# Turning the router and LoRA rows token-major with transposes and an add, in a cross-attention and MoLE feed-forward kernel

## The chip, the cores and the metric

The kernel runs on one Trainium2 chip, on its 8 cores, with the same program on each and no exchange between them. The metric is the device time in microseconds of the slowest core. In the text PE is TensorE, DVE is VectorE, ACT is ScalarE, POOL is GpSimd, SP is the engine that issues the DMAs, and PEld is TensorE's weight load.

## The reference

A batch of 4 sequences of 2048 tokens with 512 features goes through one layer: cross-attention to 154 context tokens (16 heads), then a feed-forward block in which both linear layers are a mixture of LoRA experts. Cut to what matters:

```python
x = x + _L0_xattn_ref(_layernorm(x), ctx_1024, ctx_1024, mask, Wq, Wk, Wv, Wo)
x = x + _L0_ffn_ref(_layernorm(x), W1, b1, A1, B1, R1, W2, b2, A2, B2, R2)

def _mole(x, W, b, A, Bm, Rw):                      # E = 3 experts of rank R = 8
    gates = jax.nn.softmax(jnp.einsum('bsd,de->bse', x, Rw), axis=-1)
    base = jnp.einsum('bsd,dh->bsh', x, W) + b
    z = jnp.einsum('bsd,edr->ebsr', x, A)
    zg = z * jnp.transpose(gates, (2, 0, 1))[..., None]
    return base + SCALING * jnp.einsum('ebsr,erh->bsh', zg, Bm)
h = relu(_mole(x, W1, b1, A1, B1, R1))              # 512 -> 2048
return _mole(h, W2, b2, A2, B2, R2)                 # 2048 -> 512
```

The 24 numbers z and the 3 router logits of each token are what the change is about.

## The kernel before

Each core has 1024 tokens, in two tiles of 512 (TILES), each of four sub-tiles of 128 (SUB). All the work is written out by hand, engine by engine, and semaphores order it; PE's order comes from a table (PLAN, TAIL) for the attention and from plain loops for the feed-forward part. To keep float32 accuracy a product is made of three products of a high and a low part (PARTS), both in the fast format fp32r: HI is a rounded copy, LO what is left.

The feed-forward part of tile t: `f1` makes a block of 128 hidden features (12 products of 512 columns, line 636), `f1_lora` adds LoRA and bias (line 644), ACT and DVE take the ReLU's HI and LO, `z2` adds the block to the router and LoRA rows of the second layer (line 655), `f2` adds it to the four output banks (12 products, line 673), and `lora2` ends these (line 680). `z1` makes the router and LoRA rows of the first layer from the normed input (line 603).

Both `z1` and `z2` leave their rows feature-major in one bank of PSUM: the 28 columns of `ar` (24 LoRA, 3 router, 1 spare) stand in it twice, as HI in rows 0 to 27 and as LO in rows 32 to 59, of 66 rows (ARW) in all, and the true row is the sum of both. The router needs them token-major. This is done four times, n = 1 to 4: layer 1 of tile 0 (n = 1), layer 1 of tile 1 (2), layer 2 of tile 0 (3), layer 2 of tile 1 (4). Each time:

- ACT copies the rows to SBUF (`copy_z`, line 917, recorded as line 785): `z_rows`.
- PE turns them (`turn_z`, line 611): for each sub-tile one float32 product of 128 columns of `z_rows` with `sum_parts`, a 64 x 28 matrix with ones at (i, i) and (32 + i, i). So one product turns and adds the halves. In the trace each of the four is two passes.
- DVE runs the router (`route`, lines 1195 to 1219): a copy of z out of PSUM, maximum, difference, (ACT: exponential, line 921), sum, reciprocal, gate, gated z, and the HI and LO rows `zs`. Each operation waits for the one before it by the count `gate_step`. A route waits for PE's `zs` turn of the route before it.
- PE turns `zs` back (`turn_zs`, line 618, four transposes with `ident`), waiting for the last step of the route. ACT copies the result to `zsT` (`copy_zs`), which `f1_lora` or `lora2` read.

PE has other work between these steps, in a fixed order. Around n = 1 it is four products of `f1`, turn 1, the last transposes of the attention (lines 497, 500), 14 products of `f1`, 15 of the attention (line 573), and the turn of `zs`. Between the tiles, the order is:

```python
f2(t, FC - 1, 0, 1); z1(t + 1); f2(t, FC - 1, 1, 3); turn_z(n1)      # n1 = 2
f2(t, FC - 1, 3, SUB); f1(t + 1, 0, 0, 3); turn_z(n2)                # n2 = 3
f1(t + 1, 0, 3, 6); turn_zs(n1); f1(t + 1, 0, 6, 12); f1_lora(t + 1, 0)
f1(t + 1, 1, 0, 4); turn_zs(n2); f1(t + 1, 1, 4, 12)
```

At the end turn 4 is followed by 15 products of `f2` and the turn of `zs`. The weights Wf of blocks 3 and up ("late" weights) are loaded by SP in four DMAs when the last output projection of the attention is done, and ACT, DVE and POOL split them.

Of the kernel before, what the change touches and what calls it, by code (L numbers as in the profile page):

```python
# [13 lines left out]
F32 = mybir.dt.float32  # L14
# [3 lines left out]
ALU = mybir.AluOpType  # L18
# [3 lines left out]
P = 128  # L22
# [14 lines left out]
TILE = 512  # L37
SUB = TILE // P
# [5 lines left out]
AR = ER + E + 1  # L44
Q = 32
ARW = 2 * Q + 2
# [11 lines left out]
def raw(ap):  # L58

    return ap.bitcast(F32)  # L60
# [155 lines left out]
def build(nc, xT, x, ctx, mask, Wq, Wk, Wv, Wo, Wf, AR12, Bb, out):  # L216
    with ExitStack() as stack:
        def sem(name):
            return stack.enter_context(nc.semaphore(name))
# [4 lines left out]
        mem = Memory(nc)  # L224
        ident = mem.place("ident", [P, P], F32)
        mean_of = mem.place("mean_of", [P, P], F32)
        sum_parts = mem.place("sum_parts", [2 * Q, AR], F32)
        minus_half = mem.place("minus_half", [P, 1], F32)
        stats = mem.place("stats", [P, 6], F32)
        moments = mem.place("moments", [P, 2 * TILES, SUB, 2], F32)  # L230
# [18 lines left out]
        xn_at = mem.at  # L249
        xn = mem.place("xn", [P, SUB, D], F32)  # L250
        zsT0 = mem.place("zsT0", [STACK, TILE], F32R)
        z_rows = mem.place("z_rows", [2 * Q, TILE], F32)
        zs = mem.place("zs", [P, SUB, 3, Q], F32R)
        z = mem.place("z", [P, SUB, AR], F32)
        zg = mem.place("zg", [P, SUB, ER], F32)
# [78 lines left out]
        def bank_of(a):  # L334
            return (*two, pv_bank)[turns[a][0]]
# [4 lines left out]
        def z_bank(n):  # L340
            if n == 1:
                return bank_of(("Z", 0))
            return two[0] if n == 2 else two[1]
# [7 lines left out]
        constants = sem("constants")  # L351
# [3 lines left out]
        ident_step = sem("ident_step")  # L355
# [15 lines left out]
        z_copied, z_turned = sem("z_copied"), sem("z_turned")  # L371
        gate_step, gate_exp = sem("gate_step"), sem("gate_exp")
        zs_full, zs_copied = sem("zs_full"), sem("zs_copied")
        y2_full, y2_added = sem("y2_full"), sem("y2_added")
        stored = sem("stored")
        GATE_STEPS = 9
        ATT_VARS = TILES * SUB


# [21 lines left out]
        def subs(t, s):  # L401
            return t * SUB + s + 1
# [17 lines left out]
        with nc.Block() as block:  # L420
# [51 lines left out]
            def _(pe):  # L472
# [134 lines left out]
                def turn_z(n):  # L607

                    pe.wait_ge(z_copied, n)
                    for s in range(SUB):  # L610
                        last = pe.matmul(z_bank(n)[:, s * AR:(s + 1) * AR], z_rows[:, s * P:(s + 1) * P],  # L611
                                         sum_parts[:, :], start=True, stop=True)
                    last.then_inc(z_turned, 1)

                def turn_zs(n):
                    pe.wait_ge(gate_step, n * GATE_STEPS)
                    for s in range(SUB):
                        last = pe.transpose(z_bank(n)[0:STACK, s * P:(s + 1) * P],
                                            raw(zs[:, s, :, :]).rearrange("p a b -> p (a b)"), ident[:, :])
                    last.then_inc(zs_full, 1)  # L620
# [162 lines left out]
            def _(act):  # L783
                def copy(place, source):
                    return nc.scalar.activation(place, source, ACT.Copy)  # L785
# [124 lines left out]
                def copy_z(n):  # L910
                    if n <= TILES:
                        act.wait_ge(z1_full, n)
                    else:
                        act.wait_ge(z2_full, n - TILES)
                    if n > 1:
                        act.wait_ge(z_turned, n - 1)
                    copy(z_rows[:, :], z_bank(n)[0:2 * Q, :]).then_inc(z_copied, 1)

                def gate_exps(n):
                    act.wait_ge(gate_step, n * GATE_STEPS - (GATE_STEPS - 3))  # L920
                    nc.scalar.activation(g_exp[:, :, :], g_exp[:, :, :], ACT.Exp).then_inc(gate_exp, 1)

                def copy_zs(n):
# [68 lines left out]
            def _(dve):  # L992
# [188 lines left out]
                def route(n):  # L1181

                    done = (n - 1) * GATE_STEPS

                    def after(k):
                        dve.wait_ge(gate_step, done + k)

                    logits = z[:, :, ER:ER + E]
                    if n == 1:

                        dve.wait_ge(zeros, 4)
                    else:
                        dve.wait_ge(zs_full, n - 1)
                    dve.wait_ge(z_turned, n)
                    nc.vector.tensor_copy(z[:, :, :].rearrange("p s c -> p (s c)"),
                                          z_bank(n)[:, 0:SUB * AR]).then_inc(gate_step, 1)
                    after(1)
                    nc.vector.tensor_reduce(g_top[:, :], logits, AX.X, ALU.max).then_inc(gate_step, 1)
                    after(2)
                    nc.vector.tensor_tensor(g_exp[:, :, :], logits, g_top[:, :].unsqueeze(2).to_broadcast([P, SUB, E]),  # L1200
                                            ALU.subtract).then_inc(gate_step, 1)
                    dve.wait_ge(gate_exp, n)
                    nc.vector.tensor_reduce(g_sum[:, :], g_exp[:, :, :], AX.X, ALU.add).then_inc(gate_step, 1)
                    after(4)
                    nc.vector.reciprocal(g_inv[:, :], g_sum[:, :]).then_inc(gate_step, 1)
                    after(5)
                    nc.vector.scalar_tensor_tensor(out=gate[:, :, :], in0=g_exp[:, :, :], scalar=1.0 / R,
                                                   in1=g_inv[:, :].unsqueeze(2).to_broadcast([P, SUB, E]),
                                                   op0=ALU.mult, op1=ALU.mult).then_inc(gate_step, 1)
                    after(6)  # L1210
                    nc.vector.tensor_tensor(zg[:, :, :].rearrange("p s (e r) -> p s e r", e=E),
                                            z[:, :, 0:ER].rearrange("p s (e r) -> p s e r", e=E),
                                            gate[:, :, :].unsqueeze(3).to_broadcast([P, SUB, E, R]),
                                            ALU.mult).then_inc(gate_step, 1)
                    after(7)
                    nc.vector.tensor_copy(zs[:, :, 0:2, 0:ER],
                                          zg[:, :, :].unsqueeze(2).to_broadcast([P, SUB, 2, ER])).then_inc(gate_step, 1)
                    after(8)
                    nc.vector.tensor_tensor(zs[:, :, 2, 0:ER], zg[:, :, :], raw(zs[:, :, 0, 0:ER]),
                                            ALU.subtract).then_inc(gate_step, 1)  # L1220

# [67 lines left out]
            def _(pool):  # L1289
                def power(i, s, n):  # L1290

                    pool.wait_ge(var_done, n)
                    nc.gpsimd.tensor_tensor(rstd[:, i, s:s + 1], var_eps[:, i, s:s + 1], minus_half[:, :], ALU.pow).then_inc(rstd_done, 1)  # L1293
# [43 lines left out]
                def normalise(u):  # L1337
                    pool.wait_ge(inv_done, u + 1)
                    if u >= RING:
# [10 lines left out]
                nc.gpsimd.memset(mean_of[:, :], 1.0 / D).then_inc(constants, 1)  # L1350
                nc.gpsimd.memset(minus_half[:, :], -0.5)
                nc.gpsimd.memset(ident[:, :], 0.0).then_inc(ident_step, 1)
                nc.gpsimd.memset(sum_parts[:, :], 0.0).then_inc(ident_step, 1)
                pool.wait_ge(ident_step, 2)
                nc.gpsimd.affine_select(out=ident[:, :], in_=ident[:, :], compare_op=ALU.not_equal, fill=1.0,
                                        base=0, pattern=[[-1, P]], channel_multiplier=1).then_inc(constants, 1)
                nc.gpsimd.affine_select(out=sum_parts[:, :], in_=sum_parts[:, :], compare_op=ALU.not_equal,
                                        fill=1.0, base=0, pattern=[[-1, AR]], channel_multiplier=1).then_inc(ident_step, 1)
                pool.wait_ge(ident_step, 3)
                nc.gpsimd.affine_select(out=sum_parts[:, :], in_=sum_parts[:, :], compare_op=ALU.not_equal,  # L1360
                                        fill=1.0, base=-Q, pattern=[[-1, AR]], channel_multiplier=1).then_inc(constants, 1)

                nc.gpsimd.memset(normed[:, :, :], 0.0).then_inc(zeros, 1)
                nc.gpsimd.memset(raw(keys[:, G // 2:G, :, :, :]), 0.0).then_inc(keys_zeroed, 1)
# [6 lines left out]
                for u in range(ALL_UNITS):  # L1371
                    for a in POWERS.get(u, ()):
                        if a[0] == "stats":
                            power(a[1], a[2], subs(a[1], a[2]))
                        else:
                            prepare(a)
                    normalise(u)
                    for a in POOL.get(u, ()):
                        prepare(a, u)
                    if u == 12:  # L1380
                        pool.wait_ge(wlo["lora"], LORA)
                        nc.gpsimd.memset(raw(zs[:, :, :, :]), 0.0).then_inc(ident_step, 1)
                        pool.wait_ge(ident_step, 4)
                        nc.gpsimd.memset(raw(zs[:, :, 0:2, ER:ER + 1]), 1.0).then_inc(zeros, 1)
                for t in range(1, TILES):
                    for s in range(SUB):
# [62 lines left out]
```

## Time and profile before

| | |
|---|---|
| time, median of 3 runs | 380.74 us (380.2 to 381.15) |
| span of the profiled execution, slowest core (4) | 377.8 us |
| spans of the other cores | 372.2 to 377.4 us |
| PE busy in the span | 358.2 us, 95% |
| DVE, ACT, POOL busy | 186.3, 158.8, 98.3 us |
| granted TensorE clock, dies 0 and 1 | 0.985 and 0.990 of full speed |

The profiled execution is known by its span, from the first to the last instruction; what lies around it is counted in the time but not in the span. The profile is that of the slowest core. Up to about 139 us it is attention, in which all engines and the loads share the path; behind that it is the feed-forward part with the end of the attention. In a timeline a row can merge several instructions of one kind (x8): its start is that of the first. A product's recorded end lies well behind the next one's start, so the pace of PE is read from the starts of rows.

### The profile page before, as it was taken

Reading aid. Unit: us, or ns where it says so; the run is one execution under the profiler, and the core shown is the slowest. Engines: PE = TensorE matmul, PEld = TensorE weight load, DVE = VectorE, ACT = ScalarE, POOL = GpSimd, SP = SyncE. Lnnn points to the kernel's source line nnn. Section 1 sums busy time; section 2 is a strip of 40 time slices with the busy share of each in tenths; the row PEclk is TensorE's granted clock in tenths of the full one; section 3 lists DMA queues with packets and bytes.
Section 4 is the critical chain, followed back from the end, with each engine's and each line's share of the span. In section 5 each row is a group of like instructions: output and inputs, shape, how many; then the busy total and the mean of one; then the engine's idle time right before and its main releaser. Section 6 shows DMA issues by size and latency. Waiting matters only on the chain.

```text
span 377.8 us, 4918 instructions; the slowest of 8 cores (372.2 to 377.8 us)
## 1 busy us (share of the span) xinstructions
PE 358.2 (95%) x1690; PEld 288.5 (76%) x1690; DVE 186.3 (49%) x563; ACT 158.8 (42%) x457; POOL 98.3 (26%) x122
## 2 busy tenths in 40 slices
PE   7688898889999999999999999999999999999995
PEld 7566677667888877887878777877788778777774
DVE  4579998799887994424352523223431010101023
ACT  3647987989887797302232222222211010101010
POOL 9245767649657466000000000000000000000000
PEclk9988999899999999999999999999999999999998
DMA  7996205400003013007940000000030000000002
GB/s 127 287 304 136 54 10 180 155 0 2 1 3 105 8 23 147 0 0 212 333 180 0 0 3 0 0 2 0 0 113 0 0 2 0 0 2 0 0 2 111
DMA packets 12472, 23.61 MB, mean 62 GB/s; under 512 B 960, under 2 KB 3520, under 8 KB 11968
## 3 DMA queue, kind: packets, MB, share of 16 engines
q1 hardware_dynamic: 12448, 23.30, 20.6%
q8 instruction: 14, 0.23, 0.2%
q14 instruction: 10, 0.08, 0.1%
HBM read 20.25 MB, written 2.10 MB: 59 GB/s over the span
## 4 chain that ended last, share of the span: by engine, by line
PE 78%; DVE 11%; DMA 5%; SPq 2%; issue 2%; POOL 2%; DVEq 0%; ACT 0%; ACTq 0%
PE bank L636 24%; PE bank L673 23%; PE bank L573 16%; DVE probs L1147 4%; PE bank L655 4%; DMA wq_raw<-Wq 3%; PE bank L487 2%; PE bank L644 2%; PE bank L497 2%; DMA xT_raw<-xT 2%; DVE pT L995 1%; PE bank L551 1%; SPq L428 1%; DVE wq L995 1%; PE bank L611 1%
## 5 line engine op out<-in xcount | busy, mean ns | idle before, releaser
L1177 DVE SCALAR_TENSOR_TENSOR hid_pair<-bank,hid_pair 128x512 fp32r<-128x512 f32 x30 | 20.7, 691 | 123.8 <-ACT hid_pair L929 123.8
L929 ACT ACTIVATE hid_pair<-bank 128x512 fp32r<-128x512 f32 x30 | 17.8, 598 | 146.1 <-PE bank L644 146.1
L636 PE MATMUL bank<-xnT,wf_late 128*128 128x512 f32 x312 | 76.9, 394 | 0.0
L673 PE MATMUL bank<-wf_late,hid_pair 128*128 128x512 f32 x288 | 70.7, 392 | 0.0
L636 PEld LDWEIGHTS bank<-xnT,wf_late 128*128 128x128 f32 x312 | 58.5, 187 | 15.3
L673 PEld LDWEIGHTS bank<-wf_late,hid_pair 128*128 128x128 f32 x288 | 53.9, 188 | 12.1
L888 ACT ACTIVATE probs<-probs,neg_top 128x154 f32<-128x154 f32 x128 | 52.5, 415 | 7.5 <-DVE neg_top L1147 7.2
L1147 DVE CUSTOM_DVE_ANT_0 probs<-bank,bias,rstd 128x154 f32<-128x154 f32 x128 | 40.7, 374 | 9.9 <-PE bank L487 8.1
L1343 POOL TENSOR_TENSOR normed<-probs,inv_total 128x512 f32<-128x512 f32 x32 | 33.4, 1043 | 36.0 <-DVE inv_total L1156 34.0
L487 PE MATMUL bank<-keys,qT 128*128 128x308 f32 x128 | 27.5, 326 | 3.7 <-DVE neg_top L1147 1.9
L1293 POOL TENSOR_TENSOR rstd<-var_eps,minus_half 128x1 f32<-128x1 f32 x16 | 10.3, 645 | 79.3 <-DVE var_eps L1066 64.6
L487 PEld LDWEIGHTS bank<-keys,qT 128*128 128x128 f32 x128 | 20.7, 191 | 11.0 <-DVE neg_top L1147 6.7
L573 PE MATMUL bank<-xnT,wq 128*128 128x512 f32 x96 | 26.1, 421 | 2.6 <-DVE wq L995 1.5
L573 PE MATMUL bank<-pT,vals 128*128 128x512 f32 x96 | 26.5, 420 | 0.8 <-DVE pT L995 0.8
L888 ACT ACTIVATION_READ_ACCUMULATOR probs<-probs,neg_top 128x1 f32 x128 | 24.5, 191 | 0.0
L573 PEld LDWEIGHTS bank<-xnT,wq 128*128 128x128 f32 x96 | 18.5, 200 | 7.2 <-issue 3.2
L995 DVE TENSOR_TENSOR pT<-bank,pT 128x512 fp32r<-128x512 f32 x32 | 21.9, 683 | 2.7 <-ACT pT L785 2.5
L573 PE MATMUL bank<-wo,oT 128*128 128x512 f32 x96 | 23.0, 394 | 0.0
L573 PEld LDWEIGHTS bank<-pT,vals 128*128 128x128 f32 x96 | 18.1, 198 | 4.9 <-DVE pT L995 1.4
L573 PEld LDWEIGHTS bank<-wo,oT 128*128 128x128 f32 x96 | 17.7, 188 | 3.6
L785 ACT ACTIVATE pT<-bank 128x512 fp32r<-128x512 f32 x32 | 19.0, 594 | 2.9 <-PE bank L500 2.7
L497 PE MATMUL bank<-ident,normed 128*128 128x128 f32 x128 | 19.2, 272 | 0.0
(125 smaller groups left out, 498.5 us busy)
## 6 DMA issues: line engine op xcount, KB each, us to landing
wf_late_raw<-Wf SPq DMA_DIRECT2D x2, 2048.0 KB, 20.4
out<-xrow SPq DMA_DIRECT2D x8, 256.0 KB, 2.2
wf_late_raw<-Wf SPq DMA_DIRECT2D x1, 1536.0 KB, 12.3
xT_raw<-xT SPq DMA_DIRECT2D x4, 256.0 KB, 10.6
xrow<-x SPq DMA_DIRECT2D x4, 256.0 KB, 13.1
wv_raw<-Wv SPq DMA_DIRECT2D x1, 1024.0 KB, 18.0
xT_raw<-xT SPq DMA_DIRECT2D x1, 1024.0 KB, 6.9
wo_raw<-Wo SPq DMA_DIRECT2D x1, 1024.0 KB, 9.9
```

The costliest lines, as they stand in the source:

```text
L487: last = pe.matmul(score_bank[p][:, 0:PAIR], qT[:, g % 2, p, s * P:(s + 1) * P], keys[:, g, p, j, :], start=(j == HI), stop=(j == LO))
L497: pe.transpose(p_bank[u % 2][:, h * P:(h + 1) * P], normed[:, u % RING, h * P:(h + 1) * P], ident[:, :])
L573: last = pe.matmul(place[:, 0:cols], *pairs[n], start=(n == 0), stop=(n == len(pairs) - 1))
L636: pe.matmul(f1_bank[j % 2][:, :], wf(j, 0, i)[:, c * P:(c + 1) * P], xnT[:, k, c, :], start=(n == 0), stop=False)
L673: pe.matmul(y_bank[s][:, :], hid(j, i)[:, s * P:(s + 1) * P], wf(j, 1, k), start=(j == 0 and (i, k) == PARTS[0]), stop=False)
L785: return nc.scalar.activation(place, source, ACT.Copy)
L888: last = nc.scalar.activation(own, own, ACT.Exp, bias=neg_top[:, u % DEPTH, h:h + 1], scale=-1.0, accum_out=total[:, u % DEPTH, h:h + 1])
L929: nc.scalar.activation(hid(j, HI), f1_bank[j % 2][:, :], ACT.Relu).then_inc(h_hi, 1)
L995: return nc.vector.tensor_tensor(place, whole, raw(high), ALU.subtract)
L1147: last = nc.vector.tensor_tensor_reduce(out=probs[:, u % DEPTH, h, :], in0=score_bank[h // 2][:, cols], in1=bias[:, t, s, :], scale=rstd[: ...
L1177: nc.vector.scalar_tensor_tensor(out=hid(j, LO), in0=f1_bank[j % 2][:, :], scalar=0.0, in1=raw(hid(j, HI)), op0=ALU.max, op1=ALU.subtract) ...
L1343: nc.gpsimd.tensor_tensor(own[:, 0:HG * P].rearrange("p (h k) -> p h k", h=HG), probs[:, u % DEPTH, :, 0:P], inv.to_broadcast([P, HG, P]), ...
```

## The change

The matrix `sum_parts` goes, with a memset and two other instructions on POOL that made it. `z_rows` has all 66 rows of the bank in place of 64. `turn_z` makes four transposes of 66 x 128 with a 66 x 66 corner of `ident`, each one instruction, into 264 columns of the bank in place of 112. HI and LO parts of a token's rows then stand side by side, at columns 0 to 27 and 32 to 59 of each 66. DVE copies the LO part out (in place of the sum), and adds the HI part from PSUM to it: one more operation in each route, with a wait for the copy. The route has 10 steps, not 9, and the counts that others wait for follow. No instruction changes its place among the others.

```diff
-        sum_parts = mem.place("sum_parts", [2 * Q, AR], F32)
...
-        z_rows = mem.place("z_rows", [2 * Q, TILE], F32)
+        z_rows = mem.place("z_rows", [ARW, TILE], F32)
...
-        GATE_STEPS = 9
+        GATE_STEPS = 10
...
                     pe.wait_ge(z_copied, n)
                     for s in range(SUB):
-                        last = pe.matmul(z_bank(n)[:, s * AR:(s + 1) * AR], z_rows[:, s * P:(s + 1) * P],
-                                         sum_parts[:, :], start=True, stop=True)
+                        last = pe.transpose(z_bank(n)[:, s * ARW:(s + 1) * ARW], z_rows[:, s * P:(s + 1) * P],
+                                            ident[0:ARW, 0:ARW])
                     last.then_inc(z_turned, 1)
...
-                    copy(z_rows[:, :], z_bank(n)[0:2 * Q, :]).then_inc(z_copied, 1)
+                    copy(z_rows[:, :], z_bank(n)[0:ARW, :]).then_inc(z_copied, 1)
...
                 def gate_exps(n):
-                    act.wait_ge(gate_step, n * GATE_STEPS - (GATE_STEPS - 3))
+                    act.wait_ge(gate_step, (n - 1) * GATE_STEPS + 4)
...
                     dve.wait_ge(z_turned, n)
-                    nc.vector.tensor_copy(z[:, :, :].rearrange("p s c -> p (s c)"),
-                                          z_bank(n)[:, 0:SUB * AR]).then_inc(gate_step, 1)
+                    turned = z_bank(n)[:, 0:SUB * ARW].rearrange("p (s c) -> p s c", s=SUB)
+                    nc.vector.tensor_copy(z[:, :, :], turned[:, :, Q:Q + AR]).then_inc(gate_step, 1)
                     after(1)
+                    nc.vector.tensor_tensor(z[:, :, :], turned[:, :, 0:AR], z[:, :, :], ALU.add).then_inc(gate_step, 1)
+                    after(2)
                     nc.vector.tensor_reduce(g_top[:, :], logits, AX.X, ALU.max).then_inc(gate_step, 1)
...
                 nc.gpsimd.memset(ident[:, :], 0.0).then_inc(ident_step, 1)
-                nc.gpsimd.memset(sum_parts[:, :], 0.0).then_inc(ident_step, 1)
...
-                nc.gpsimd.affine_select(out=sum_parts[:, :], in_=sum_parts[:, :], compare_op=ALU.not_equal,
-                                        fill=1.0, base=0, pattern=[[-1, AR]], channel_multiplier=1).then_inc(ident_step, 1)
-                pool.wait_ge(ident_step, 3)
-                nc.gpsimd.affine_select(out=sum_parts[:, :], in_=sum_parts[:, :], compare_op=ALU.not_equal,
-                                        fill=1.0, base=-Q, pattern=[[-1, AR]], channel_multiplier=1).then_inc(constants, 1)
```

## Rows read from the trace of the kernel before

**Rows 1.** The page: busy time of the engines, and the chain that ended last.
```profile
PE 358.2 (95%) x1690; PEld 288.5 (76%) x1690; DVE 186.3 (49%) x563; ACT 158.8 (42%) x457; POOL 98.3 (26%) x122
...
PE 78%; DVE 11%; DMA 5%; SPq 2%; issue 2%; POOL 2%; DVEq 0%; ACT 0%; ACTq 0%
```

**Rows 2.** By stretch: length; busy PE, PEld, DVE, ACT, POOL; clock, DMA, GB/s.
```profile
25.00:36.00 11.00, 9.46 (x49) 7.89 (x48) 10.49 (x41) 8.14 (x31) 6.99 (x9) 0.84 0.80 193
...
126.00:139.00 13.00, 12.32 (x76) 10.22 (x75) 12.51 (x50) 10.65 (x37) 7.71 (x12) 1.00 0.00 1
...
266.40:274.00 7.60, 7.60 (x42) 5.92 (x41) 3.86 (x19) 2.21 (x5) 0.00 (x0) 1.00 0.00 0
```

**Rows 3.** Groups by line from 139 us: busy us, mean ns | idle before, releaser.
```profile
L1224 DVE TENSOR_TENSOR xrow<-bank,xrow 128x512 f32<-128x512 f32 x8 | 5.0, 683 | 3.2 <-PE bank L680 3.2
...
L611 PE MATMUL bank<-sum_parts,z_rows 64*128 64x28 f32 x32 | 4.3, 272 | 0.0
...
L1195 DVE COPY z<-bank 128x112 f32<-128x112 f32 x4 | 1.1, 273 | 9.9 <-PE bank L611 8.5 <-PE bank L618 1.4
```

**Rows 4.** Timeline, PE at 283 us: start us, us, engine, line, operation, count.
```profile
283.73 2.89 PE L673 MATMUL bank<-wf_early,hid_pair 128*128 128x512 f32 x12
...
286.46 0.62 PE L655 MATMUL bank<-hid_pair,ar 128*66 128x512 f32 x2
```

**Rows 5.** The same view, second and third turn: PE, its weight load (PEld), DVE.
```profile
265.02 1.54 PE L673 MATMUL bank<-wf_late,hid_last 128*128 128x512 f32 x6
...
266.49 1.07 PE L611 MATMUL bank<-sum_parts,z_rows 64*128 64x28 f32 x8
...
267.50 0.96 PE L673 MATMUL bank<-wf_late,hid_last 128*128 128x512 f32 x3
...
268.30 0.85 PE L636 MATMUL bank<-xnT,wf_early 128*128 128x512 f32 x3
...
270.89 0.60 PE L618 MATMUL bank<-ident,zs 128*96 128x128 f32 x4
...
271.24 1.65 PE L636 MATMUL bank<-xnT,wf_early 128*128 128x512 f32 x6
...
271.52 0.28 DVE L1195 COPY z<-bank 128x112 f32<-128x112 f32 x1 [1.43 <-PE bank L618]
...
272.72 0.40 PE L644 MATMUL bank<-zsT,b1s 96*128 96x512 f32 x1
...
274.00 0.39 PEld L618 LDWEIGHTS bank<-ident,zs 128*96 128x96 f32 x4 [0.39 <-DVE zs L1219]
```

**Rows 6.** The same view, first turn, PE.
```profile
148.18 1.07 PE L611 MATMUL bank<-sum_parts,z_rows 64*128 64x28 f32 x8
...
149.19 0.66 PE L497 MATMUL bank<-ident,normed 128*128 128x128 f32 x4
...
149.68 0.27 PE L500 MATMUL bank<-ident,normed 128*128 128x128 f32 x1
```

**Rows 7.** The same view, fourth turn, PE.
```profile
364.33 1.54 PE L673 MATMUL bank<-wf_late,hid_pair 128*128 128x512 f32 x6
...
365.80 1.07 PE L611 MATMUL bank<-sum_parts,z_rows 64*128 64x28 f32 x8
...
366.80 3.02 PE L673 MATMUL bank<-wf_late,hid_pair 128*128 128x512 f32 x12
...
370.34 0.60 PE L618 MATMUL bank<-ident,zs 128*96 128x128 f32 x4
```

**Rows 8.** The same view: POOL at the start; late weights, issue and use.
```profile
21.37 0.56 POOL L1293 TENSOR_TENSOR rstd<-var_eps,minus_half 128x1 f32<-128x1 f32 x1 [9.95 <-DVE var_eps L1036]
...
169.89 8.76 SPq L463 DMA_DIRECT2D wf_late_raw<-Wf  x4
...
176.73 2.19 ACT L785 ACTIVATE wf_late<-wf_late_raw 128x512 fp32r<-128x512 f32 x4
```

**Rows 9.** The same view, PE at a lower clock.
```profile
31.12 4.55 PE L573 MATMUL bank<-xnT,wq 128*128 128x512 f32 x12 [1.30 <-DVE wq L995]
```

More of the change, by code:

```diff
@@ L1194, in route @@
                     dve.wait_ge(z_turned, n)
-                    nc.vector.tensor_copy(z[:, :, :].rearrange("p s c -> p (s c)"),
-                                          z_bank(n)[:, 0:SUB * AR]).then_inc(gate_step, 1)
+                    turned = z_bank(n)[:, 0:SUB * ARW].rearrange("p (s c) -> p s c", s=SUB)
+                    nc.vector.tensor_copy(z[:, :, :], turned[:, :, Q:Q + AR]).then_inc(gate_step, 1)
                     after(1)
+                    nc.vector.tensor_tensor(z[:, :, :], turned[:, :, 0:AR], z[:, :, :], ALU.add).then_inc(gate_step, 1)
+                    after(2)
                     nc.vector.tensor_reduce(g_top[:, :], logits, AX.X, ALU.max).then_inc(gate_step, 1)
-                    after(2)
+                    after(3)
                     nc.vector.tensor_tensor(g_exp[:, :, :], logits, g_top[:, :].unsqueeze(2).to_broadcast([P, SUB, E]),
@@ L1203, in route @@
                     nc.vector.tensor_reduce(g_sum[:, :], g_exp[:, :, :], AX.X, ALU.add).then_inc(gate_step, 1)
-                    after(4)
+                    after(5)
                     nc.vector.reciprocal(g_inv[:, :], g_sum[:, :]).then_inc(gate_step, 1)
-                    after(5)
+                    after(6)
                     nc.vector.scalar_tensor_tensor(out=gate[:, :, :], in0=g_exp[:, :, :], scalar=1.0 / R,
@@ L1209, in route @@
                                                    op0=ALU.mult, op1=ALU.mult).then_inc(gate_step, 1)
-                    after(6)
+                    after(7)
                     nc.vector.tensor_tensor(zg[:, :, :].rearrange("p s (e r) -> p s e r", e=E),
@@ L1214, in route @@
                                             ALU.mult).then_inc(gate_step, 1)
-                    after(7)
+                    after(8)
                     nc.vector.tensor_copy(zs[:, :, 0:2, 0:ER],
                                           zg[:, :, :].unsqueeze(2).to_broadcast([P, SUB, 2, ER])).then_inc(gate_step, 1)
-                    after(8)
+                    after(9)
                     nc.vector.tensor_tensor(zs[:, :, 2, 0:ER], zg[:, :, :], raw(zs[:, :, 0, 0:ER]),
@@ L1352, in _ @@
                 nc.gpsimd.memset(ident[:, :], 0.0).then_inc(ident_step, 1)
-                nc.gpsimd.memset(sum_parts[:, :], 0.0).then_inc(ident_step, 1)
-                pool.wait_ge(ident_step, 2)
+                pool.wait_ge(ident_step, 1)
                 nc.gpsimd.affine_select(out=ident[:, :], in_=ident[:, :], compare_op=ALU.not_equal, fill=1.0,
                                         base=0, pattern=[[-1, P]], channel_multiplier=1).then_inc(constants, 1)
-                nc.gpsimd.affine_select(out=sum_parts[:, :], in_=sum_parts[:, :], compare_op=ALU.not_equal,
-                                        fill=1.0, base=0, pattern=[[-1, AR]], channel_multiplier=1).then_inc(ident_step, 1)
-                pool.wait_ge(ident_step, 3)
-                nc.gpsimd.affine_select(out=sum_parts[:, :], in_=sum_parts[:, :], compare_op=ALU.not_equal,
-                                        fill=1.0, base=-Q, pattern=[[-1, AR]], channel_multiplier=1).then_inc(constants, 1)
                 nc.gpsimd.memset(normed[:, :, :], 0.0).then_inc(zeros, 1)
@@ L1382, in _ @@
                         nc.gpsimd.memset(raw(zs[:, :, :, :]), 0.0).then_inc(ident_step, 1)
-                        pool.wait_ge(ident_step, 4)
+                        pool.wait_ge(ident_step, 2)
                         nc.gpsimd.memset(raw(zs[:, :, 0:2, ER:ER + 1]), 1.0).then_inc(zeros, 1)
```

## The prediction

> **What bounds the kernel now.** The page first: PE is busy 95% of the span, and the chain that ended last is PE for 78% [rows 1]. An average over stages says little, so the stretches come next [rows 2]. Until about 139 us PE, DVE, ACT and the loads take turns (12.32 us of PE beside 12.51 us of DVE in 126 to 139); nothing that the change touches there is waited for. Behind 139 us, in the stretch around the second and third turn (266.4 to 274.0), PE is busy for all 7.60 us, DVE for 3.86. So from there the rule is: what PE no longer does comes off the end, unless PE then arrives early somewhere and waits. All four turns of the router and LoRA rows (line 611) lie there, at 148, 266, 269 and 366 us, and each is eight passes, 32 in all [rows 3].
>
> **What a turn costs PE now.** Twelve 512-column products take from 283.73 to 286.46, 0.2275 us each [rows 4]. By that pace the six products from 265.02 are done at 266.385, yet the turn's first pass begins at 266.49: 0.105 us late, the weight load not taken ahead. Eight passes hold PE until 267.50, 1.01 us. The three products behind take 0.80 us (267.50 to 268.30) in place of 0.68, another 0.12 for the load they could not take ahead [rows 5]. Together 1.23 us.
>
> **What four transposes cost.** The nearest row is the turn of zs (line 618), four transposes with 128 moving columns: 270.89 to 271.24, with nothing lost ahead of it, and six products behind it that take 1.48 us (271.24 to 272.72) in place of 1.365; together 0.46 us [rows 5]. That is the upper end for the new turn, whose transposes have only 66 moving columns. Weights of 96 columns (zs) and of 128 (line 497: four transposes and what is lost ahead of them in 149.19 to 149.68) go at nearly the same 0.11 us each [rows 5, 6], so the moving columns seem to set the pace; in proportion (66 of 128) it is 0.057 us, 0.23 for four, the lower end. I take 0.07 us each with a little behind them, 0.30 us a turn, nearer to the lower end because the weight's width didn't show. A rule of the Trainium skill speaks for the upper end: page "TensorE: Matmul & The Clock Gate", section "LDWEIGHTS (loading the stationary operand)", has a load take its columns over 1.2 GHz, however many rows, which for 128 columns gives an estimate of 0.107 us a transpose whatever moves, and the sum would be 2.2 us in place of 2.6. The trace doesn't bear it out for zs, whose 96 columns would then load in 0.08 us and not set the pace of 0.11.
>
> **First turn.** Ahead of it some 0.10 us is lost as there, eight passes take 148.18 to 149.19, and the four transposes behind take 0.49 us (149.19 to 149.68) instead of about 0.44 [rows 6]: 1.16 us. Less 0.30 is 0.86 us. The route on DVE begins only when the last probabilities are split, and is wanted behind fifteen products, so its longer chain is covered; without that cover it would cost 0.31 us.
>
> **Second and third turn.** Here the chain on DVE decides. From the copy of z (271.52) to the turn of zs that waits for it (274.00, PE's load idle 0.39 us until zs) are 2.48 us [rows 5]. The change adds one operation, an add of 112 elements with one operand in PSUM. Its nearest row is the copy of the same 112 elements from PSUM, 0.27 us [rows 3], and with the step to the next operation I take 0.31. At most it is as dear as the add with 512 elements from PSUM, 0.68 us [rows 3]; as little as nothing is excluded, since it waits for the copy. So a route takes 2.79 us. Now: the second turn starts at 266.385 without the late start. The copy of z begins 0.63 us behind the first transpose in the zs case (270.89 to 271.52); three narrower steps less, 0.52: 266.90. zs is there at 269.69. PE, though, needs 0.30 for the turn, six products (1.37), 0.30 for the third turn and three products (0.68), and is ready at 269.04: it waits 0.65 us where it didn't wait before (270.89). The zs transposes start at 269.69; the third route starts 0.67 us behind (0.04 for a load not taken ahead), at 270.36, and is done at 273.15, against 274.00 now. PE is ready at about 272.7 and waits 0.45 us. Behind it the order is as before: 0.85 us gained for two turns, not 1.86, because the two routes, 0.31 us longer each, become what PE waits for. Between 274 and the end of the first tile's adds nothing else is queued that DVE or ACT would deliver late, as both come along with the earlier zs.
>
> **Fourth turn.** Six products from 364.33 end at 365.695, the passes run 365.80 to 366.80, and behind them as above 0.12: 1.22 us, less 0.30 is 0.92 us. zs would be there at 365.695 + 0.52 + 2.79 = 369.01, PE after fifteen products at 365.695 + 0.30 + 3.41 = 369.41 (370.34 now) [rows 7]. So 0.4 us cover the longer route; gone, it would cost what it is longer by.
>
> **The rest.** Three GpSimd instructions at the start go; GpSimd then waits 9.95 us for DVE in any case, so nothing. The loads of the late weights are issued when the last output projection is done (169.89) [rows 8], a point on PE that comes 0.86 us earlier too. The copy of z_rows takes 66 partitions in place of 64, nothing.
>
> **Sum.** 0.86 + 0.85 + 0.92 = 2.63 us. With the turn at 0.46 it is 0.70 + 0.70 + 0.76 = 2.2; at 0.23 it is 2.8; with the add at 0.68 the middle falls to 0.05 and the sum to about 1.8. The profiled execution's span is 377.8 us, and would be 375.2; the median of the runs, 380.74, lies 2.9 us above the span, which the change doesn't touch. So 378.1 us.
>
> **Rivals.** *A smaller gain.* Either the edges stay (PE loads late around these transposes too: 0.2 us a turn) together with the slow pace, or the late weights come no earlier, since eight cores load them at once, and the first turn's 0.86 is lost at 179 us. For it: ACT takes the late weights at 176.73 without having been idle, 6.8 us behind the issue [rows 8], so they come hardly ahead of need. Against it: no edge ahead of the zs transposes. Either gives about 1.7 us, 379.0. *Not what it says.* If a transpose with 66 rows were split in two passes, as the fp32 product is, eight passes of 0.11 stay (0.9 us a turn): 0.3 at either end, and in the middle the longer routes take what is gained. 0.6 us, 380.1, no change that can be told. Against it: lines 497 and 618 are one pass each, and 66 rows are less than their 128. *Slower, by the clock.* PE gets short transposes and two new waits of 0.65 and 0.45 us around 270 us. If its granted clock fell to half there and at the other two places, each spell would cost what it did in 25 to 36 us, where the granted clock was 0.84 and twelve products took 4.55 us in place of 2.89 [rows 2, 4, 9]: 1.7 us, three of them 5.0, less 2.6: 2.4 us slower, 383.1. It decides from two spells on. Against it stands 126 to 139 us, dense with transposes and with PE idle 0.7 us, at a clock of 1.00 [rows 2]. The same page of the Trainium skill, section "Part 4: PE-mode transpose", says that transposes don't count as work for the full clock in the way that products do, which is this mechanism; the row just named doesn't bear it out.
>
> **How the numbers follow.** The forecast has 0.74 (377.6 to 378.9), the smaller gain 0.11 (379.0), no real change 0.10 (380.1, with the spread of the runs), the slower one 0.05 (383.1). About 0.3%, 1.1 us, is what a measurement of this kernel can tell from no change. Faster by over 0.3%: the first two less a rest for the spread, 0.82; within 0.3%: 0.13; slower: 0.05. The range takes the forecast, its bounds and the smaller gain, with half a microsecond for the runs' own spread (380.2 to 381.15): 377.3 to 379.6.
>
> **What would show it.** In the new profile: 16 passes for the turns, not 32, at 0.06 to 0.11 us; no late start ahead of them; a turn under 0.5 us; one more DVE operation of about 0.28 us behind each copy of z; at the second and third turn of zs PE waits of some 0.6 and 0.4 us ended by DVE; none at the first and fourth; the clock at 1.00 behind 139 us. The prediction is wrong if PE waits at the fourth turn, if the late weights come last at 179 us, or if the stage ahead of 139 us ends at another time.

## The result and the profile after

The changed kernel takes 377.66 us (median of 5 runs, 377.02 to 378.7) against 380.74 (5 runs): a ratio of 0.9915, 95% interval 0.9888 to 0.9941. By the ratio that is 3.2 us less, and between 2.2 and 4.3; the medians are 3.08 apart. The forecast was 378.1, a gain of 2.6. Runs in which the cores of one die had a markedly lower granted clock and took some per cent longer are left out of every ratio here.

In the profiled execution the span of the slowest core went from 377.8 to 375.9 us, 1.9 less. Of the list of cores (span, mean granted clock):

```profile
core 0: 375.2 us, clock 0.986
...
core 5: 375.9 us, clock 0.975
```

Core 5 is the slowest, and its clock is below that of core 0. By stretches of core 5 (columns as in [rows 2]) it fell in the midst of dense products, where no turn lies:

```profile
180.00:190.00 10.00, 10.00 (x39) 8.18 (x38) 3.60 (x6) 3.28 (x6) 0.00 (x0) 0.81 1.03 357
```

Cores 4 to 7, one die, had such a spell of 0.81 between 160 and 190 us in this execution, and it made their feed-forward part 1.5 to 2.4 us longer; cores 0 to 3 had none. The span therefore tells little of the change. On core 5 the first product of f1 starts at 145.38 us and the last product at 371.62, so 1.69 of the 1.9 us come from an earlier start than the 147.07 on the slowest core before, and only 0.25 from what lies between them. So what the change does is read from core 0, and from one stretch: from the start of the first product of f1 to the start of the last product. In the kernel before (core 4) these are the rows

```profile
147.07 1.19 PE L636 MATMUL bank<-xnT,wf_early 128*128 128x512 f32 x4
```

```profile
373.56 0.40 PE L680 MATMUL bank<-b2s,zsT 96*128 96x512 f32 x1
```

and 226.49 us lie between them. After, on core 0, it happens to begin at the same 147.07 us. The first turn, PE alone:

```profile
147.07 1.18 PE L635 MATMUL bank<-xnT,wf_early 128*128 128x512 f32 x4
...
148.09 0.41 PE L610 MATMUL bank<-ident,z_rows 66*128 66x66 f32 x4
...
148.33 0.61 PE L496 MATMUL bank<-ident,normed 128*128 128x128 f32 x4
...
148.78 0.27 PE L499 MATMUL bank<-ident,normed 128*128 128x128 f32 x1
...
155.59 0.60 PE L617 MATMUL bank<-ident,zs 128*96 128x128 f32 x4
```

Four transposes take 148.09 to 148.33, and the four behind them 0.45 us; before, the passes ran 148.18 to 149.19 and the transposes behind took 0.49 [rows 6]. The turn of zs comes at 155.59 without a wait. The second and third turn, and the routes:

```profile
264.05 1.53 PE L672 MATMUL bank<-wf_late,hid_last 128*128 128x512 f32 x6
...
265.42 0.41 PE L610 MATMUL bank<-ident,z_rows 66*128 66x66 f32 x4
...
265.63 0.95 PE L672 MATMUL bank<-wf_late,hid_last 128*128 128x512 f32 x3
...
265.93 0.28 DVE L1195 COPY z<-bank 128x112 f32<-128x112 f32 x1 [4.29 <-PE bank L610]
...
266.24 0.27 DVE L1197 TENSOR_TENSOR z<-bank,z 128x112 f32<-128x112 f32 x1
...
266.42 0.86 PE L635 MATMUL bank<-xnT,wf_early 128*128 128x512 f32 x3
...
267.33 0.95 PE L635 MATMUL bank<-xnT,wf_early 128*128 128x512 f32 x3
...
268.71 0.39 PEld L617 LDWEIGHTS bank<-ident,zs 128*96 128x96 f32 x4 [0.87 <-DVE zs L1220]
...
268.72 0.64 PE L617 MATMUL bank<-ident,zs 128*96 128x128 f32 x4 [0.44 <-DVE zs L1220]
...
269.39 0.27 DVE L1195 COPY z<-bank 128x112 f32<-128x112 f32 x1 [0.73 <-PE bank L617]
...
270.60 0.40 PE L643 MATMUL bank<-zsT,b1s 96*128 96x512 f32 x1
...
270.83 1.10 PE L635 MATMUL bank<-xnT,wf_early 128*128 128x512 f32 x4
...
272.18 0.39 PEld L617 LDWEIGHTS bank<-ident,zs 128*96 128x96 f32 x4 [0.69 <-DVE zs L1220]
```

The six products from 264.05 are done at 265.415, and the first transpose starts at 265.42: no late start, where it was 0.105 us late before [rows 5]. Four take 0.21 us, and three products behind take 0.79 (265.63 to 266.42) in place of 0.68: 0.32 us a turn, not 1.23. On DVE the add (L1197) follows the copy. Then PE waits: after the three products from 267.33 it would be ready at about 268.12, and starts the turn of zs at 268.72; the four from 270.83 are done at about 271.76, and zs is there for 272.18. These are waits of 0.60 and 0.42 us, both ended by zs from DVE (the brackets count otherwise: 0.44 from the modelled end of the last product, 0.87 and 0.69 from the end of the load before, while a product still runs, which adds 0.27 to either wait). Before the change PE did not wait at the second turn of zs, and by the same count 0.12 us at the third (0.39 for the load [rows 5]). From the copy of z at 269.39 to the turn that waits for it are 2.79 us, 2.48 before [rows 5]. The fourth turn:

```profile
362.52 1.55 PE L672 MATMUL bank<-wf_late,hid_pair 128*128 128x512 f32 x6
...
363.91 0.41 PE L610 MATMUL bank<-ident,z_rows 66*128 66x66 f32 x4
...
364.13 3.02 PE L672 MATMUL bank<-wf_late,hid_pair 128*128 128x512 f32 x12
...
366.90 0.26 DVE L1220 TENSOR_TENSOR zs<-zg,zs 128x96 fp32r<-128x96 f32 x1
...
367.66 0.60 PE L617 MATMUL bank<-ident,zs 128*96 128x128 f32 x4
...
370.89 0.40 PE L679 MATMUL bank<-b2s,zsT 96*128 96x512 f32 x1
```

Here zs is ready at 367.16 (366.90 and 0.26), and PE comes to it at 367.66 in its own time. The last product starts at 370.89: the stretch is 223.82 us, 2.67 less. The turns as a group (busy us, mean ns, idle before, as in [rows 3]):

```profile
L610 PE MATMUL bank<-ident,z_rows 66*128 66x66 f32 x16 | 1.6, 224 | 0.0
```

These are sixteen transposes in place of 32 passes. The add takes 0.27 us each time. The clock around the turns, core 0, as in [rows 2]:

```profile
265.30:272.20 6.90, 6.21 (x35) 4.47 (x33) 4.43 (x21) 2.21 (x5) 0.00 (x0) 1.00 0.00 0
```

| from the first product of f1 to | before, core 4 | after, core 0 | gained by then |
|---|---|---|---|
| first turn of zs | 9.44 | 8.52 | 0.92 |
| third turn of zs | 126.93 | 125.11 | 1.82 |
| fourth turn of zs | 223.27 | 220.59 | 2.68 |
| last product | 226.49 | 223.82 | 2.67 |

### The profile page after: what moved, and what is told of

Read it like the earlier page. It is cut to its first block, busy times and chain, and to the rows that moved or that the text cites. A ratio compares the mean times of both kernels' runs of the same rounds, so it can differ in the third digit from the quotient of the medians.

```text
span 375.9 us, 4885 instructions; the slowest of 8 cores (368.9 to 375.9 us)
## 1 busy us (share of the span) xinstructions
PE 355.9 (95%) x1674; PEld 288.1 (77%) x1674; DVE 186.3 (50%) x567; ACT 158.4 (42%) x457; POOL 98.0 (26%) x119
## 4 chain that ended last, share of the span: by engine, by line
PE 75%; DVE 10%; DMA 5%; SPq 3%; ACT 3%; issue 2%; POOL 1%; DVEq 0%; ACTq 0%
PE bank L672 23%; PE bank L635 23%; PE bank L572 15%; PE bank L654 4%; DMA wk_raw<-Wk 3%; DVE probs L1146 3%; PE bank L486 2%; PE bank L643 2%; PE bank L496 2%; SPq L444 1%; DVE pT L994 1%; ACT probs L887 1%; DMA keys<-k_parts 1%; PE bank L602 1%; DVE qT L994 1%
## 5 line engine op out<-in xcount | busy, mean ns | idle before, releaser
L635 PE MATMUL bank<-xnT,wf_late 128*128 128x512 f32 x312 | 77.7, 397 | 0.0
```

The lines of the kernel that those rows point to most:

```text
L635: pe.matmul(f1_bank[j % 2][:, :], wf(j, 0, i)[:, c * P:(c + 1) * P], xnT[:, k, c, :], start=(n == 0), stop=False)
```

## The experiments

The measure is the stretch above, read on a core whose clock was 1.00 behind 139 us; within a kernel it differs by less than 0.1 us from core to core there (but for one core of the kernel before, which had to wait for late weights). Run times scattered too much to tell tenths of a microsecond; where a ratio to the kernel before has an interval, it is given.

**Does PE wait for the routes?** First the longer route alone, with the old turns:

```diff
+                    nc.vector.tensor_tensor(z, z_bank(n)[:, 0:SUB * AR], z, ALU.max)   # in each route, 10 steps
```

> The kernel before, with one more operation in each route (the maximum of z and its own source in PSUM, which leaves z as it is); the turns stay eight passes. The measure is the stretch from the first product of f1 to the last product, on cores with the clock at 1.00 behind 139 us: 226.49 us before, 223.83 after the change. Theory: only the third route is waited for in the kernel before, so the stretch is 0.31 us longer, 226.80, and PE waits about 0.45 us at the third turn of zs. Rival 1, every longer route between the tiles is on the path: 0.62 longer, 227.1. Rival 2, the routes are hidden altogether: 226.5.

Timeline, first and last product and the weight load of the third turn of zs:

```profile
145.94 1.19 PE L636 MATMUL bank<-xnT,wf_early 128*128 128x512 f32 x4
...
273.18 0.39 PEld L618 LDWEIGHTS bank<-ident,zs 128*96 128x96 f32 x4 [0.69 <-DVE zs L1222]
...
372.74 0.40 PE L680 MATMUL bank<-b2s,zsT 96*128 96x512 f32 x1
```

The stretch is 226.80 us, 0.31 more. The weight load of the third turn of zs was idle 0.39 us until zs came before the change [rows 5], and is idle 0.69 now. Less the 0.27 us that are no wait of PE, that is 0.12 us before and 0.42 now. The second turn does not wait. So only one of the four longer routes costs anything as long as the turns are slow. Then the other way round, the new turns without the longer route:

```diff
-                    nc.vector.tensor_tensor(z[:, :, :], turned[:, :, 0:AR], z[:, :, :], ALU.add)
```

> The changed kernel without the add: the LO halves of the router and LoRA rows are left out, so a route has nine steps again. Theory: PE waits for the two routes between the tiles, so taking 0.30 us from each gives 0.60 us: stretch 223.23 us, waits at the second and third turn of zs of about 0.3 and 0.1 us in place of 0.6 and 0.4. Rival, the add is hidden beside PE's products: 223.83, as with it.

```profile
142.47 1.18 PE L635 MATMUL bank<-xnT,wf_early 128*128 128x512 f32 x4
...
263.80 0.39 PEld L617 LDWEIGHTS bank<-ident,zs 128*96 128x96 f32 x4 [0.56 <-DVE zs L1218]
...
266.96 0.39 PEld L617 LDWEIGHTS bank<-ident,zs 128*96 128x96 f32 x4 [0.39 <-DVE zs L1218]
...
365.67 0.40 PE L679 MATMUL bank<-b2s,zsT 96*128 96x512 f32 x1
```

This kernel drops the LO halves, and the copy takes the HI halves. The stretch is 223.20 us, 0.62 less than with the add. The loads of zs are idle 0.56 and 0.39 us in place of 0.87 and 0.69. So the add's price is 0.31 us in each of the two routes between the tiles and nothing in the other two.

**Which turn brings what?** The change at the first and fourth turn alone:

```diff
+                        if n in (1, 4):                 # else the old product with sum_parts and nine steps
+                            last = pe.transpose(...)
```

> The change at the first and fourth turn alone; the second and third turn and their routes as before. Theory: 0.92 and 0.87 us, so the stretch is 224.70 us, and the two turns between the tiles bring only 0.87 of the whole 2.66. Rival, each of the four turns brings a like share: 225.16 us. Second rival, the turns at the ends bring little since something else is then late: 226 or more.

```profile
146.08 1.18 PE L644 MATMUL bank<-xnT,wf_early 128*128 128x512 f32 x4
...
272.10 0.39 PEld L626 LDWEIGHTS bank<-ident,zs 128*96 128x96 f32 x4 [0.39 <-DVE zs L1234]
...
370.79 0.40 PE L688 MATMUL bank<-b2s,zsT 96*128 96x512 f32 x1
```

The stretch is 224.71 us: 1.78 of the 2.67 us come from the two turns at the ends, 0.89 from the two between the tiles. The load of the third turn is idle 0.39 us until zs comes, as before the change. The time against the kernel before: 0.9958 (0.9935 to 0.998).

**What sets the pace of a transpose?** All 128 rows of the bank are copied and turned:

```diff
-                        last = pe.transpose(z_bank(n)[:, s * ARW:(s + 1) * ARW], ..., ident[0:ARW, 0:ARW])
+                        last = pe.transpose(z_bank(n)[:, s * 128:(s + 1) * 128], ..., ident[0:128, 0:128])
```

> The changed kernel with all 128 rows of the bank copied and turned, so each transpose has 128 moving columns in place of 66; the weights are 128 columns wide as before. Theory, the moving columns set the pace: 0.108 us a transpose in place of 0.056, 0.2 us more for the first and the fourth turn each, 0.2 for the two between the tiles, stretch 224.4 us. Rival, something fixed or the weight load sets it: 0.056 again, 223.83 us.

```profile
145.00 1.18 PE L635 MATMUL bank<-xnT,wf_early 128*128 128x512 f32 x4
...
263.55 0.60 PE L610 MATMUL bank<-ident,z_rows 128*128 128x128 f32 x4
...
263.90 0.95 PE L672 MATMUL bank<-wf_late,hid_last 128*128 128x512 f32 x3
...
369.32 0.40 PE L679 MATMUL bank<-b2s,zsT 96*128 96x512 f32 x1
```

Four transposes now take 263.55 to 263.90, 0.35 us, in place of 0.21, with the same weights of 128 columns. The stretch is 224.32 us, 0.50 more. So it is not the weights' columns that set the pace, nor a fixed cost, and turning 66 rows in place of 128 is worth half a microsecond in the kernel. The identity of a transpose is square, so rows and moving columns grew together in this run. That the moving columns set the pace, and not the rows, is argued and not shown for transposes: among products the one of f1_lora has 96 rows and takes 270.60 to 270.83 us (above), as long as its neighbours with 128.

**Can the new waits be taken away?** The turns of zs are put later in PE's order:

```diff
-                        f1(t + 1, 0, 3, 6)
+                        f1(t + 1, 0, 3, 10)
                         turn_zs(n1)
-                        f1(t + 1, 0, 6, 12)
+                        f1(t + 1, 0, 10, 12)
+                        f1(t + 1, 1, 0, 3)
                         f1_lora(t + 1, 0)
-                        f1(t + 1, 1, 0, 4)
+                        f1(t + 1, 1, 3, 11)
                         turn_zs(n2)
-                        f1(t + 1, 1, 4, 12)
+                        f1(t + 1, 1, 11, 12)
                         f1_lora(t + 1, 1)
+                        f1(t + 1, 2, 0, 4)              # the rest of it where it was
                         lora2(t)
```

> The changed kernel with both turns of zs between the tiles put later in PE's order (seven products of f1 ahead of the first in place of three, fourteen between the two in place of eleven) and lora2 moved behind four products of the next f1; nothing else. Theory: PE's waits of 0.6 and 0.4 us, and the loads not taken ahead behind them (0.04 each), are the whole price of the longer routes, so they go: stretch 222.75 us in place of 223.83, 1.1 us faster than the changed kernel. Rival: the wait moves on (zsT for lora2, or the split of the first hidden block, comes late): 223.3 us or more.

```profile
145.83 1.18 PE L635 MATMUL bank<-xnT,wf_early 128*128 128x512 f32 x4
...
267.81 0.60 PE L617 MATMUL bank<-ident,zs 128*96 128x128 f32 x4
...
271.51 0.60 PE L617 MATMUL bank<-ident,zs 128*96 128x128 f32 x4
...
368.51 0.40 PE L679 MATMUL bank<-b2s,zsT 96*128 96x512 f32 x1
```

Neither turn of zs has idle time ahead of it, and nothing else is late: 222.68 us, 1.14 less than the changed kernel, on all eight cores. The time against the kernel before is 375.21 us, a ratio of 0.9896 (0.9869 to 0.9923). The intervals of this and of the changed kernel overlap, so it is the stretch that shows which is faster. The same order with the old turns:

> The kernel before with the same later turns of zs. Theory: there PE waits only at the third turn, 0.12 us and 0.04 behind it, so the stretch is 226.33 us in place of 226.49; the order is worth 1.1 us only where the turns are transposes. Rival: the order is good by itself: 225.4.

```profile
144.46 1.19 PE L636 MATMUL bank<-xnT,wf_early 128*128 128x512 f32 x4
...
370.80 0.40 PE L680 MATMUL bank<-b2s,zsT 96*128 96x512 f32 x1
```

226.34 us, 0.15 less than before: the order had almost nothing to give until the turns were fast.

**One operation in place of two.** Copy and add become a reduction over the two halves:

```diff
+                    halves = turned[:, :, 0:2 * Q].rearrange("p s (h c) -> p s c h", h=2)[:, :, 0:AR, :]
+                    nc.vector.tensor_reduce(z[:, :, :], halves, AX.X, ALU.add)
```

> The changed kernel with copy and add replaced by one DVE reduction over both halves from PSUM (224 elements in). Theory: a route loses a step of 0.30 us, the reduction takes about 0.11 more than the copy, so 0.2 less in each of the two routes that PE waits for: stretch 223.45 us. Rival: the reduction with its strided source takes as long as the two operations, 223.83.

```profile
143.13 1.18 PE L635 MATMUL bank<-xnT,wf_early 128*128 128x512 f32 x4
...
265.28 0.39 DVE L1196 TENSOR_REDUCE z<-bank 128x112 f32<-128x224 f32 x1 [0.74 <-PE bank L617]
...
366.59 0.40 PE L679 MATMUL bank<-b2s,zsT 96*128 96x512 f32 x1
```

The reduction takes 0.39 us, copy and add with the step between them 0.58. The stretch is 223.46 us, 0.36 less for two routes. With the later turns as well:

> Both: later turns of zs and one reduction in place of copy and add. Theory: with the later turns PE waits for no route any more, so the shorter route brings nothing more: 222.75 us, as later_turns. Rival: some of the wait is still there and the reduction takes it: 222.4.

```profile
144.94 1.18 PE L635 MATMUL bank<-xnT,wf_early 128*128 128x512 f32 x4
...
367.62 0.40 PE L679 MATMUL bank<-b2s,zsT 96*128 96x512 f32 x1
```

222.68 us, no different from the later turns alone (ratio of the times 0.9899, 0.9864 to 0.9935): once PE waits for no route, a shorter one is worth nothing. The later turns alone, or with the reduction, are the fastest of the kernels run.

## Why the prediction held, and where it was off

- **The turn.** Forecast 0.30 us in place of 1.23, measured 0.32. The parts were off and cancel, which is luck: 0.28 us for the four transposes and 0.02 behind them were forecast, and 0.21 and 0.11 measured. The wide turn bears out the choice between the two ends: a transpose with 66 rows and moving columns takes 0.06 us, one with 128 of both 0.11, with weights of 128 columns in both. The rule of the Trainium skill, page "TensorE: Matmul & The Clock Gate", section "LDWEIGHTS (loading the stationary operand)", by which a load of 128 columns is estimated at 0.107 us, does not set the pace of these transposes: four, each with such a load, started within 0.21 us.
- **First turn.** Forecast 0.86 us, measured 0.92. The turn itself cost less there, 0.24 us, because transposes and not products follow it and lose nothing.
- **Second and third turn.** Forecast 0.85, measured 0.90, and 0.89 by what is left when the ends alone are changed. The mechanism is shown from both sides: the longer route alone costs 0.31, and taking the add away gives 0.62. The waits were forecast at 0.65 and 0.45 and are 0.60 and 0.42.
- **Fourth turn.** Forecast 0.92, measured 0.86 to the turn of zs; there was no wait, as forecast. What makes the 0.06 us between them is open.
- **The sum.** Forecast 2.63 us, measured 2.67 in the stretch. The medians are 3.08 apart; the rest is not explained by the change, and lies within the spread of the runs: on the cores of either kernel the stretch begins anywhere between 140.7 and 147.1 us. That the median came within 0.5 us of 378.1 is in part luck, as these differences are no smaller. The forecast's span, 375.2 us, was missed: it was 375.9, with the lower clock on core 5. The 2.9 us between span and median, which the forecast took over, set the median beside the span of a quicker execution: in each run of the changed kernel the time is 1.8 us above the span of its slowest core, and so it is in the runs of the kernel before that go with the experiments.
- **The rest.** The late weights on core 0:

```profile
175.68 2.20 ACT L784 ACTIVATE wf_late<-wf_late_raw 128x512 fp32r<-128x512 f32 x4
...
178.17 2.96 PE L635 MATMUL bank<-xnT,wf_late 128*128 128x512 f32 x12
```

  They are issued at 168.95 and taken by ACT at 175.68, against 169.89 and 176.73 [rows 8]. Their first products start at 178.17 without a wait, against 179.11 before. So they come earlier with PE and are not late.

- **The rivals.** The smaller gain asked for edges on both sides with the slow pace, or for late weights that don't move. The edge behind stayed (0.11 us at the second turn) but not the one ahead, the pace was not slow, and the late weights moved. The split in two passes didn't: there are 16 transposes. The clock did not fall around the turns (1.00 in 265.3 to 272.2 us, with both waits in it). The same page of the Trainium skill, section "Part 4: PE-mode transpose", says that transposes don't count as work for the full clock in the way that products do; with products around them no run here shows that.
- **What missed.** The forecast wanted the clock at 1.00 everywhere behind 139 us. On one die of the profiled execution it was 0.81 for a part of 160 to 190 us. That step failed, though not by the mechanism of the rival: no turn lies there, and in five of the six other kernels with these transposes no core had such a spell. The kernel before has lower clocks too: in six of its nine executions run beside the 128-wide kernel, two or four cores had a mean clock of 0.91 to 0.92. So the new transposes are not needed for it. What starts such a spell was not tested.

## What to carry to other kernels

On a kernel bound by PE's order, an operation is priced by the starts of the rows around it, with what it costs its neighbours: of the 1.23 us that a turn took, 0.22 lay in late starts ahead of it and behind it. Follow a gain to the next place where the fast engine meets a chain of another one: the two turns between the tiles brought 0.9 of the 1.8 us that they freed, and moving the consumers later in PE's order gave 1.1 back. A shorter chain is worth something only as long as somebody waits for its end.

## What the runs showed of the hardware

- A float32 transpose with 66 moving columns (and rows) takes 0.06 us, and one with 128 takes 0.11 us, with weights of 96 or 128 columns alike.
- Among products in fp32r, a turn by float32 products made PE late on both sides (0.105 us ahead of the passes, 0.12 behind). A turn by float32 transposes did so only behind it (0.11), and not when other transposes followed (0.45 us for four, in place of 0.49).
- DVE reduces two halves of 112 elements from PSUM in 0.39 us, 0.12 more than a copy of one half (0.27), and less than copy and add with the step between them (0.58).
- Granted clocks of 0.81 came in two of the ten executions profiled, by pairs of cores and not on a whole die at once. In the changed kernel they came on cores 4 and 5 from 164 us (5 and 14 us long) and on 6 and 7 from 173 us (12 us long). In the 128-wide kernel, whose one run took 390.2 us, they came on cores 0 and 1 from 10 us and on 4 and 5 from 27 us, on all four until 186 to 193 us but for short spells at half the clock; on cores 2 and 3 from 343 us to the last products, when cores 0 and 1 were at 1.00 again; and on 6 and 7 not at all. Cores 0 and 2 of the latter, by stretches:

```profile
140.00:160.00 20.00, 19.50 (x95) 16.17 (x95) 13.12 (x42) 12.76 (x39) 10.55 (x12) 0.81 0.23 80
...
350.00:360.00 10.00, 10.00 (x40) 7.95 (x39) 1.38 (x2) 1.80 (x3) 0.00 (x0) 0.81 0.00 0
```

  The Trainium skill, page "TensorE: Matmul & The Clock Gate", section "Seeing it yourself", tells of a limit that takes a whole die to 13/16 of the clock once three of its cores run dense matmuls, and holds it while the load lasts. The value agrees with 0.81. The rest does not agree here: all eight cores ran dense products in all ten executions, in eight of them there was no such spell, pairs of cores of one die differed, and on cores 0, 1, 4 and 5 the clock was back at 1.00 by 193 us, with more than 180 us of products to come.
